# Chunk maxima taken from two PSUM banks by one VectorE instruction, in a kernel of three attentions

## What was changed

One reduction now reads two adjacent banks (4 and 5, or 6 and 7) and writes two maxima, after both chunks were written. `w1_free` counts pairs, and only the even chunk matmuls wait, each for the pair that last held its two banks. The counts for a batch are changed to match.

```diff
--- before.py
+++ after.py
@@ -55,7 +55,9 @@
 
 W_HEAD = 2 + 4 * QT + 1
 W_SELF, W_CROSS = 4 * QT + 1, 16 * QT + 1
+F_SELF, F_CROSS = 2 * QT + 1, 8 * QT + 1
 W_BATCH1 = NG * (W_SELF + W_CROSS)
+F_BATCH1 = NG * (F_SELF + F_CROSS)
 E_BATCH1 = NG * G * (QT + KT)
 POOL_BATCH = 5
 DVE_HEAD, DVE_BATCH = 4, 93
@@ -69,6 +71,11 @@
 def w_before(unit):
 
     return min(unit, NG) * W_SELF + max(unit - NG, 0) * W_CROSS
+
+
+def f_before(unit):
+
+    return min(unit, NG) * F_SELF + max(unit - NG, 0) * F_CROSS
 
 
 OUT_BANKS, V_BANKS = (0, 1, 4, 5), (2, 3, 6, 7)
@@ -719,8 +726,8 @@
                         pe.wait_ge(s[f"stack_loaded{p}"], b * (12 * 16 * NG) + 12 * 16 * (unit // 2 + 1))
                     if c == 2 and i == q == 0:
                         pe.wait_ge(s[f"stack_more{p}"], b * (6 * 16 * NG // 2) + 6 * 16 * ((unit - NG) // 2 + 1))
-                    if n >= 4:
-                        pe.wait_ge(s["w1_free"], b * W_BATCH1 + w_before(unit) + n - 3)
+                    if n >= 4 and n % 2 == 0:
+                        pe.wait_ge(s["w1_free"], b * F_BATCH1 + f_before(unit) + n // 2 - 1)
                     pe.matmul(bank(4 + n % 4, kn), qs[p][0:MROW, i, span(P * q, P)], ks[p][0:MROW, i, span(k0, kn)],
                               start=True, stop=True).then_inc(s["w1_full"], 1)
 
@@ -740,7 +747,7 @@
                     done = b * E_BATCH1 + G * pv_before(unit)
                     tiles = b * (NG * (QT + KT)) + pv_before(unit)
                     nmax = (64 if unit + 1 >= NG else 16) if following else 0
-                    pe.wait_ge(s["w1_free"], b * W_BATCH1 + w_before(unit + 1))
+                    pe.wait_ge(s["w1_free"], b * F_BATCH1 + f_before(unit + 1))
                     pe.wait_ge(s["m1_rows"], b * (2 * NG) + unit + 1)
                     pe.wait_ge(s["vg_ready"], b * (2 * NG) + unit + 1)
 
@@ -1122,17 +1129,18 @@
                 def before_group(unit, used=None):
 
                     cross, p = unit >= NG, unit % 2
-                    base = b * W_BATCH1 + w_before(unit)
+                    base, freed = b * W_BATCH1 + w_before(unit), b * F_BATCH1 + f_before(unit)
                     parts = 4 if cross else 1
                     if used is not None:
                         after_group(used)
-                    for n in range(16 * parts):
-                        dve.wait_ge(s["w1_full"], base + n + 1)
+                    for n in range(0, 16 * parts, 2):
+                        dve.wait_ge(s["w1_full"], base + n + 2)
                         m = MC1 if cross else NQ
-                        dst = nmp[:, n % 16, n // 16:n // 16 + 1] if cross else nm[:, n:n + 1]
-                        dve.tensor_reduce(dst, ps[:, 4 + n % 4, 0:m], AX.X, ALU.max, negate=True) \
+                        c, r = n // 16, n % 16
+                        dst = nmp[:, r:r + 2, c:c + 1].rearrange("p r c -> p (r c)") if cross else nm[:, n:n + 2]
+                        dve.tensor_reduce(dst, ps[:, 4 + n % 4:6 + n % 4, 0:m], AX.X, ALU.max, negate=True) \
                            .then_inc(s["w1_free"], 1)
-                    dve.wait_ge(s["w1_free"], base + 16 * parts)
+                    dve.wait_ge(s["w1_free"], freed + 8 * parts)
                     if cross:
                         then(dve.tensor_reduce(nm[:], nmp[:], AX.X, ALU.min))
                     m = nm[:].rearrange("p (i q) -> p q i", i=G).unsqueeze(3)
```

## What the kernel has to compute

```python
def cross_attn(x, ctx, qw, kw, vw, ow, ob):
    q = linear(x, qw).reshape(Bq, Nq, H, DH)          # H, DH = 16, 16
    k = linear(ctx, kw).reshape(Bq, Nk, H, DH)        # Nq = 512; Nk = 512 (self) or 1601 (cross)
    v = linear(ctx, vw).reshape(Bq, Nk, H, DH)
    sim = jnp.einsum('bihd,bjhd->bhij', q, k) * DH ** (-0.5)
    attn = jax.nn.softmax(sim, axis=-1)
    out = jnp.einsum('bhij,bjhd->bihd', attn, v).reshape(Bq, Nq, D)
    return linear(out, ow, ob)

x = cross_attn(layernorm(x, ln1_g, ln1_b), layernorm(x, ln1_g, ln1_b), ...) + x   # self
x = cross_attn(layernorm(x, ln2_g, ln2_b), context, ...) + x                      # cross
```

## Baseline

| what | value |
|---|---|
| time, median of 3 runs (lowest to highest) | 3325.07 us (3322.05 to 3331.39) |
| span of the profiled execution | 3329.0 us |
| TensorE matmul busy | 2899.2 us (87%) |
| VectorE busy | 2271.4 us (68%) |
| ScalarE busy | 1238.3 us (37%) |
| chain that ended last: PE, DVE, issue | 69%, 12%, 7% |
| cross chunk maxima (L1133, 401 columns) | 1024 instructions, 508.6 us busy, mean 566 ns |
| self chunk maxima (L1133, 512 columns) | 256 instructions, 158.9 us busy, mean 682 ns |

### One profiled run, no edit

How to read it: one execution, slowest core, us unless ns; L and a number is a source line. 1 busy time by engine, 2 the same in 40 slices (tenths; PEclk the granted TensorE clock), 3 DMA queues, 4 the chain that set the end, 5 groups by cost and what they waited for, 6 DMA issues and landing times.

```text
span 3329.0 us, 41759 instructions
## 1 busy us (share of the span) xinstructions
PE 2899.2 (87%) x12388; PEld 1697.3 (51%) x12388; DVE 2271.4 (68%) x3919; ACT 1238.3 (37%) x2228; POOL 358.8 (11%) x252
## 2 busy tenths in 40 slices
PE   4899997789799998778889999769989999977897
PEld 3677762222477775222257777322236777722224
DVE  3798856776378875668638885668835888566762
ACT  0233324267133342426513332334642333242671
POOL 3894000200000000020000000002000000002000
PEclk7899997789899998769989999787889999977898
DMA  7000003311000002213010000231201000023210
GB/s 235 13 4 5 0 7 84 64 35 21 30 7 6 3 1 69 47 38 55 1 33 7 6 0 3 75 65 25 42 1 33 7 6 0 18 72 64 35 21 26
DMA packets 89636, 105.26 MB, mean 32 GB/s; under 512 B 13862, under 2 KB 78187, under 8 KB 89136
## 3 DMA queue, kind: packets, MB, share of 16 engines
q1 hardware_dynamic: 88944, 102.52, 13.2%
q0 software_dynamic: 512, 0.53, 0.1%
HBM read 79.00 MB, written 23.47 MB: 31 GB/s over the span
## 4 chain that ended last, share of the span: by engine, by line
PE 69%; DVE 12%; issue 7%; SPq 4%; ACT 3%; DMA 3%; POOL 0%; ACTq 0%; DVEq 0%; POOLq 0%
PE ps L754 7%; PE ps L724 6%; PE ps L773 6%; PE ps L816 4%; PE ps L611 3%; PE ps L582 3%; PE ps L583 3%; PE ps L614 3%; PE ps L612 3%; PE ps L615 3%; PE ps L613 3%; PE ps L568 3%; PE ps L599 3%; PE ps L603 3%; PE ps L602 3%
## 5 line engine op out<-in xcount | busy, mean ns | idle before, releaser
L896 ACT ACTIVATE pt<-ps 128x512 f32<-128x512 f32 x1088 | 587.8, 640 | 311.2 <-PE ps L754 310.2
L1133 DVE TENSOR_REDUCE nmp<-ps 128x1 f32<-128x401 f32 x1024 | 508.6, 566 | 141.9 <-PE ps L724 141.3
L724 PE MATMUL ps<-ks,qs 96*128 96x401 bf16 (+1 forms) x1280 | 462.4, 419 | 125.9 <-DMA qs<-scr_q 68.2
L840 ACT ACTIVATE pt<-ps 128x512 f32<-128x512 f32 x416 | 248.6, 598 | 847.7 <-PE ps L603 781.1
L754 PE MATMUL ps<-qs,ks 104*128 104x512 bf16 x1088 | 411.5, 415 | 51.4 <-DVE qs L1142 21.8
L1017 DVE TENSOR_TENSOR acc<-acc,pt 128x512 f32<-128x512 f32 x384 | 276.1, 719 | 210.2 <-ACT ph L841 200.9
L754 PEld LDWEIGHTS ps<-qs,ks 104*128 104x128 bf16 x1088 | 102.6, 101 | 458.9 <-ACT pt L896 325.4
L773 PE MATMUL ps<-pt,vg 128*32 128x512 f32 x2176 | 313.8, 642 | 11.6 <-ACT pt L896 11.6
L1019 DVE TENSOR_TENSOR pl<-pt,ph 128x512 fp32r<-128x512 f32 x416 | 301.3, 724 | 0.0
L724 PEld LDWEIGHTS ps<-ks,qs 96*128 96x128 bf16 x1280 | 132.9, 105 | 324.2 <-DVE nmp L1133 94.4
L990 DVE TENSOR_REDUCE nmp<-ps 128x1 f32<-128x402 f32 x512 | 269.5, 566 | 7.5 <-PE ps L583 4.5
(11 more groups left out here) (209 smaller groups left out, 4243.5 us busy)
## 6 DMA issues: line engine op xcount, KB each, us to landing
scr_kx<-stk SPq DMA_DIRECT2D x8, 1201.5 KB, 5.1
ks<-scr_kx SPq DMA_DIRECT2D x96, 100.1 KB, 3.5
ks<-scr_kx SPq DMA_DIRECT2D x96, 100.0 KB, 5.1
abuf<-scr_a SPq DMA_DIRECT2D x34, 256.0 KB, 2.6
ks<-scr_k SPq DMA_DIRECT2D x96, 64.0 KB, 3.0
qs<-scr_q SPq DMA_DIRECT2D x96, 64.0 KB, 2.8
qs<-scr_qx SPq DMA_DIRECT2D x96, 64.0 KB, 2.8
cn<-in_ctx SPq DMA_DIRECT2D x5, 1152.0 KB
```

Of the source, the lines that this page charges most:

```text
L724: pe.matmul(bank(4 + n % 4, kn), qs[p][0:MROW, i, span(P * q, P)], ks[p][0:MROW, i, span(k0, kn)], start=True, stop=True).then_inc(s["w1_f ...
L896: sc.activation(pt[:, n % 8, :], ps[:, score_bank(unit, n), :], ACT.Exp, scale=DH1 ** -0.5) \
L1133: dve.tensor_reduce(dst, ps[:, 4 + n % 4, 0:m], AX.X, ALU.max, negate=True) \
```

## Measured

Run time went up by 2.6%.

The changed kernel took 3412.63 us (median, 3410.27 to 3418.67) against 3327.32 us before (medians of four executions each): a ratio of 1.026, 95% interval 1.0245 to 1.0276. It is slower by about 85 us, more than twice the forecast step of 38 us, and outside the range.

The account below looks back on a forecast made before the run. Cross tiles were taken to be bound by TensorE and ScalarE, with VectorE keeping up and the four banks practically never the limit inside groups. Sum: 3325 + 48 (cross slips) - 10 (opening sweeps) = 3363 us, range 3330 to 3392.

Parts of the forecast that it names:

- forecast step: Whole kernel: slower by 38 us, from 3325 to 3363 us.
- the direction: Whole kernel: slower, chance 0.75; faster had 0.12 and within 0.3% had 0.13.
- What bounds the place: Cross tile, repeating every 3.2 us: closes on TensorE and ScalarE; VectorE keeps up, with six maxima in 2.99 us.
- The mechanism of the loss: Cross tile: banks return only in pairs, so chunk matmuls slip by 0.25 and about 0.6 us, and the values too.
- The size in cross groups: Cross groups preparing a follower: 0.4 us for 10 tiles in each of 12 groups, adding 48 us.
- Self groups: Self attention groups: a quicker backlog and a later start cancel, so no change.
- The opening sweeps: Four cross sweeps of 32 pairs save 65 ns a pair, 8 us; self attention's save some 2 us.

Follow-up runs that it names:

- the late start alone: Kernel before, single reductions and banks returned singly, but the first reduction of a pair waits until both chunks are written: 3367.64 us, ratio 1.0119.
- the return in pairs alone: Kernel before, single reductions each started once its chunk is written, but banks returned only in pairs after the second reduction: 3357.42 us, ratio 1.0083.

## Afterwards

### Why the prediction had the direction right and the size wrong

**The main cause.** TensorE writes chunks of scores into a ring of four PSUM banks, and VectorE reduces each to its maxima. The change made it a ring of two slots: a pair of banks is read only when both are written, and returned only when both are read. TensorE then stands still for banks twice in each tile, and as it runs in order, the values and the next scores move back with it: a tile of a cross group (the scores and values of one key tile, with six chunk matmuls for the next group's maxima between them) went from 3.20 to 3.82 us. With the late start alone the kernel was 1.2% slower, with the return in pairs alone 0.8%, and with both, but still one reduction a bank, 3.4%; the change itself was 2.6% slower. So the synchronization is the cause and not the longer instruction.

**What bounds the place: right for the kernel before, not for the changed one.** It was said that a cross tile closes on TensorE and ScalarE, and that VectorE keeps up. Before the change it did, with 0.22 to 0.32 us to spare in each tile. With the change the tile closes over VectorE: 1.89 us of the 3.82 are its reading of two pairs, whose end TensorE waits for. The 26 us less that VectorE's cross maxima are busy (508.6 to 482.1 us) only shorten this new wait: with single reductions under the same waits a tile took 3.94 us.

**The mechanism of the loss: right.** A chunk matmul two pairs on was said to slip by 0.25 us, and one of the pair after it by about 0.6 us, with the values behind it. Counted from the values before them, the two matmuls came 0.27 and 0.61 us later than before the change, each 0.07 us after a reduction's end, and the next values 0.62 us later.

**The size in cross groups: the step that failed most.** Having worked out about 0.6 us for the tile at hand, the prediction took 0.4 us for the average, as an estimate, because other tiles have other phases. They don't slip less: three intervals in a row were 3.83, 3.82 and 3.82 us. Cross groups grew by 6.0 us each, 12 times, 72 us, where 48 were forecast. The slip of one tile sets the start of the next: from a held matmul to VectorE's next row it is 1.87 us each time, so the loop settles on one period, and nothing averages it out.

**Self groups: wrong.** They were put at nothing, with a quicker backlog against a later start. They grew by 1.36 us each, 16 us in all. The first maximum started 0.61 us later in the mean, and the row from the first to the last, which was to be shorter, took 0.75 us longer. The backlog wasn't one unbroken run: TensorE was held for banks ahead of a block of values, so VectorE had a gap of 0.89 us before its last reductions in each of the twelve groups, and the next group's scores wait for just these. That four banks are practically never the limit inside the groups was read from waits for cross maxima alone; in a stretch of three self groups (1340 to 1400 us before the change) TensorE's weight loads waited for a maximum 10 times, 2.6 us, and after it (1362 to 1423 us) 12 times, 7.5 us.

**The opening sweeps: wrong.** The first group of each attention takes its maxima alone, in an opening sweep. A gain of 8 us in cross and 2 us in self attention was forecast for these, since pairs were costed back to back at 0.90 us on VectorE. Each of the four cross sweeps took 31.02 us against 30.94, so nothing came of the 8 us; each of the four self sweeps took 9.42 us against 9.65, a gain of 0.9 us in all. Inside a group three pairs do follow each other at 0.90 us ((2.79 - 0.99) / 2), but in the cross sweep a pair took 0.97 us. A pair of banks had to be read (0.99 us) and then returned and refilled (0.95 us) before it could be read again, with TensorE's granted clock at 0.50. The late start alone and the return in pairs alone left the sweep at 30.94 us; with both and single reductions it took 32.10 us. The prediction never asked whether a two-slot ring could be filled that fast.

Put together from the trace, cross and self groups added 88 us where 48 were forecast, and the sweeps gave less than 1 of the 10. The kernel took 85 us more; three stretches that hold mostly the first attention, which the change doesn't touch, were together 7.5 us shorter in its profile, and why is open.

**What a rule would have said.** The Trainium skill, "Perfetto Trace Analysis", section "Optimizing Scalar/DVE Operations", has both sides of this case: larger operations can help if the engine is saturated, and where ScalarE or VectorE isn't saturated but causes gaps on another engine, splitting its instructions may end the work sooner. The runs agree with the second: with single maxima, handed back one by one, the kernel took 3327 us, and with pairs, which made TensorE wait, 3413 us. The first brought nothing in the place where VectorE worked without a gap: the opening cross sweep went from 30.94 to 31.02 us, as refilling became the limit. The share of the span, 68%, doesn't tell how saturated VectorE was in the place that lost: in the cross tiles it was busy 20.25 of 22.00 us before the change.

### What to carry to other kernels

Merging two reads of a ring merges its hand-back as well: cost the later start and the later return together, as each alone cost about 1% here and both 3.4%, and do so at the clock that the producer has in that stage. Ask as well whether the reader's own time becomes a part of the loop that it was not on before. If one slip in a steady loop has been worked out from the trace, use it for every turn, not a smaller average. Where a merged read is wanted all the same, let the producer write the merged buffers side by side: here that took the loss from 2.6% to 1.0%.

### What was not expected of the hardware

A reduction over two banks (802 columns) took 990 ns where one of 401 took 566 and two back to back came 483 ns apart, and three pairs inside a group came at 0.90 us each. One over 1024 columns took 1220 ns where one of 512 took 682. From 401 to 512 columns a mean grows by 1.05 ns a column, and at that rate two banks would take 985 and 1217 ns, so reading across the bank boundary showed no cost of its own beyond a few ns.
